# Two PSUM banks exchanged between the second and third chunk of q and k, in a transformer kernel of 22 stages

### Which function is being tuned?

```python
for i in range(DEPTH):                                  # DEPTH = 4
    h = _ln(x, ln1_g[i], ln1_b[i])
    q, k, v = jnp.split(h @ w_qkv[i], 3, axis=-1)
    x = _mha(_heads(q), _heads(k), _heads(v)) @ w_sa_o[i] + b_sa_o[i] + x
    h = _ln(x, ln2_g[i], ln2_b[i])
    q = h @ w_q[i]
    k, v = jnp.split(context @ w_kv[i], 2, axis=-1)
    x = _mha(_heads(q), _heads(k), _heads(v)) @ w_ca_o[i] + b_ca_o[i] + x
    h = _ln(x, ln3_g[i], ln3_b[i])
    x = jax.nn.gelu(h @ w_ff1[i] + b_ff1[i], approximate=False) @ w_ff2[i] + b_ff2[i] + x
```

### Which lines change?

Chunk 1 of q and k goes to o_ps and chunk 2 to y_ps, the other way round than before; chunks 0 and 3 to 7 keep their banks. The waits of TensorE follow the banks: what had to be taken out of y_ps is waited for ahead of chunk 2, what had to be taken out of o_ps ahead of chunk 1. `weigh_values` of the second round, which writes o_ps, waits for chunk 1 to be copied (`qk_count(1)`), and the wait for chunk 2 moves to just before the scores, so that they and chunk 4 (in y_ps) come after it. Only `qk_bank` and the `group` of `attention` on TensorE are changed; VectorE and ScalarE take the bank from `qk_bank` and have the same instructions in the same order.

```diff
         def qk_bank(c):
 
-            return (qk_ps, y_ps, o_ps, qk_ps, y_ps, o_ps, qk_ps, y_ps)[c]
+            return (qk_ps, o_ps, y_ps, qk_ps, y_ps, o_ps, qk_ps, y_ps)[c]
...
                     qk(0)
+                    pe.wait_ge(outT_ready, n + 2)
+                    qk(1)
                     pe.wait_ge(y_taken, y_before + 1)
-                    qk(1)
-                    pe.wait_ge(outT_ready, n + 2)
                     qk(2)
                     pe.wait_ge(act_qk_ready, act_before + b.qk_count(0))
                     qk(3)
 
-                    pe.wait_ge(dve_qk_ready, dve_before + b.qk_count(2))
+                    pe.wait_ge(dve_qk_ready, dve_before + b.qk_count(1))
                     weigh_values(a, n + 1, 2, par)
                     transpose_probs(Q + 4, 4, a.keys)
                     pe.wait_ge(act_qk_ready, act_before + b.qk_count(3))
+                    pe.wait_ge(dve_qk_ready, dve_before + b.qk_count(2))
                     scores(b, n + 4, 4, 1 - par)
```

### Where does the old version spend its time?

How to read it: one execution, slowest core, us unless ns; L and a number is a source line. 1 busy time by engine, 2 the same in 40 slices (tenths; PEclk the granted TensorE clock), 3 DMA queues, 4 the chain that set the end, 5 groups by cost and what they waited for, 6 DMA issues and landing times.

```text
span 2961.0 us, 97196 instructions
## 1 busy us (share of the span) xinstructions
PE 2825.3 (95%) x33408; PEld 2528.0 (85%) x33408; DVE 2047.8 (69%) x5244; ACT 2171.4 (73%) x8512; POOL 1331.7 (45%) x1480
## 2 busy tenths in 40 slices
PE   6999998989999999999999999999899999999998
PEld 5888887777788888888888888888888888888888
DVE  5677766676776777666777766777666766767775
ACT  4777767868867777667777667777577776677775
POOL 3444455535534444454444344444344443444332
PEclk9999999998999999999999999999999999999999
DMA  4000000000000000000000000000000000000000
GB/s 109 1 4 3 0 1 12 0 11 27 18 19 1 22 9 0 26 9 1 22 9 17 9 10 0 30 1 18 17 1 22 9 0 20 15 0 1 2 0 16
DMA packets 39469, 36.42 MB, mean 12 GB/s; under 512 B 13008, under 2 KB 33744, under 8 KB 39088
## 3 DMA queue, kind: packets, MB, share of 16 engines
q1 hardware_dynamic: 39216, 33.14, 4.1%
HBM read 32.09 MB, written 1.05 MB: 11 GB/s over the span
## 4 chain that ended last, share of the span: by engine, by line
PE 84%; DVE 8%; issue 4%; ACT 3%; DVEq 1%; DMA 0%; POOL 0%; ACTq 0%; SPq 0%
PE o_ps L1073 14%; PE score_ps L1048 14%; PE y_ps L1086 12%; PE pT_both L1062 9%; PE qk_ps L1017 5%; PE qk_ps L1019 4%; PE qk_ps L1018 4%; PE y_ps L1017 3%; DVE qkT L790 3%; PE o_ps L1019 2%; PE y_ps L1018 2%; PE o_ps L1017 2%; PE y_ps L1019 2%; PE o_ps L1018 2%; PE y_ps L1281 2%
## 5 line engine op out<-in xcount | busy, mean ns | idle before, releaser
L435 POOL TENSOR_TENSOR probs<-probs,rinv 128x480 f32<-128x480 f32 (+1 forms) x896 | 901.0, 1014 | 1208.3 <-DVE rinv L785 1207.4
L552 ACT ACTIVATE probs<-score_ps,negmax 128x128 f32<-128x128 f32 (+1 forms) x3584 | 1248.0, 375 | 112.4 <-DVE negmax L780 112.4
L552 ACT ACTIVATION_READ_ACCUMULATOR probs<-score_ps,negmax 128x1 f32 x3584 | 787.0, 220 | 0.0
L780 DVE TENSOR_REDUCE negmax<-score_ps 128x4 f32<-128x480 f32 (+1 forms) x896 | 569.7, 668 | 225.8 <-PE score_ps L1048 223.2
L561 ACT ACTIVATE pT<-pT_both 128x1024 f32<-128x1024 f32 (+1 forms) x448 | 461.6, 1030 | 224.0 <-PE pT_both L1062 216.6
L1073 PE MATMUL o_ps<-pT,v_sb 120*64 120x128 f32 (+3 forms) x7168 | 490.4, 279 | 44.6 <-DVE qkT L790 25.4
L1048 PE MATMUL score_ps<-qkT 64*128 64x120 f32 (+3 forms) x7168 | 505.8, 281 | 18.7 <-ACT probs L552 16.0
L1073 PEld LDWEIGHTS o_ps<-pT,v_sb 120*64 120x64 f32 (+3 forms) x7168 | 382.6, 133 | 132.0 <-issue 89.2
L1048 PEld LDWEIGHTS score_ps<-qkT 64*128 64x128 f32 (+1 forms) x7168 | 442.2, 190 | 29.4 <-ACT probs L552 13.1
L1086 PEld LDWEIGHTS y_ps<-wo_sb,outT 128*128 128x128 f32 x3328 | 405.7, 192 | 35.9 <-issue 15.9
L805 DVE COPY outT<-o_ps 128x512 f32<-128x512 f32 (+1 forms) x448 | 305.7, 682 | 168.5 <-PE o_ps L1073 147.6
(11 more groups left out here) (139 smaller groups left out, 5066.1 us busy)
## 6 DMA issues: line engine op xcount, KB each, us to landing
w_raw<-L_xattn_w_qkv SPq DMA_DIRECT2D x12, 512.0 KB, 4.8
w_raw<-L_xattn_w_kv SPq DMA_DIRECT2D x8, 384.0 KB, 5.2
wo_sb<-L_xattn_w_sa_o SPq DMA_DIRECT2D x8, 256.0 KB
w_raw<-L_xattn_w_q SPq DMA_DIRECT2D x4, 512.0 KB, 3.7
wo_sb<-L_xattn_w_ca_o SPq DMA_DIRECT2D x8, 256.0 KB
obias<-out_biases SPq DMA_DIRECT2D x1, 1408.0 KB, 12.0
w_raw<-L_xattn_Wq SPq DMA_DIRECT2D x2, 512.0 KB, 4.3
wo_sb<-L_xattn_Wo SPq DMA_DIRECT2D x4, 256.0 KB
```

Source lines behind the costliest of these rows:

```text
L435: nc.gpsimd.tensor_tensor(p, p, r, ALU.mult).then_inc(probs_ready, 1)
L552: e = nc.scalar.activation(probs[:, q % 4, h, 0:keys], score_bank(q)[:, h, 0:keys], ACT.Exp, bias=negmax[:, q % 4, h:h + 1], accum_out=sum ...
L780: nc.vector.tensor_reduce(negmax[:, q % 4, :], score_bank(q)[:, :, 0:keys], AX.X, ALU.max, negate=True).then_inc(negmax_ready, 1)
```

### How fast was the old version?

| | |
|---|---|
| median of three runs | 2960.59 us |
| time of the profiled execution | 2962.79 us |
| span of the profiled execution | 2961.0 us |
| granted clock of TensorE, mean | 0.991 |
| TensorE, matmuls (PE) | 2825.3 us busy, 95% |
| TensorE, weight loads (PEld) | 2528.0 us, 85% |
| VectorE (DVE) | 2047.8 us, 69% |
| ScalarE (ACT) | 2171.4 us, 73% |
| GpSimd (POOL) | 1331.7 us, 45% |
| chain of work that ended last | PE 84%, DVE 8%, issue 4%, ACT 3% |

### What was predicted before the run?

The prediction took TensorE to bound the kernel, its matmuls busy for 95% of the span. It summed 28.5 - 2 - 2 = 24.5 us saved, 2960.6 - 24.5 = 2936 us, range 2929 to 2946.

### Did it help?

Change in run time: -1.0%.

The kernel after takes 2929.9 us, the median of four runs (2928.36 to 2932.11), beside 2959.68 us for the kernel before in the same count of runs: 29.8 us less, ratio 0.9897, interval 0.9884 to 0.9909. The profiled execution took 2928.36 us, with a span of 2926.6 us beside 2961.0 us, 34.4 us less, at a granted clock of 0.992 beside 0.991. Timed once more beside the experiments it was 2927.06 us against 2963.36 us, ratio 0.9871 (0.9853 to 0.9888).

What follows compares the result with a forecast made beforehand.

Steps and rivals of the forecast that it cites:

- where the stop is and what ends it: At `weigh_values`, once per group: VectorE's second copy ends the 0.27 us stop; with banks swapped, o_ps is free before chunk 3 ends.
- chunk 2 has time: Ahead of the scores: chunk 2 is wanted only after eight-head products and transposes of about 1.7 us, and by chunk 4 later.
- the stop itself: At `weigh_values`, waiting for VectorE's second copy: 104 stops, 28.5 us together, predicted to go away whole.
- the earlier wait for outT: At chunk 1, which needs the copy of o_ps to outT one chunk (0.69 us) earlier: estimated cost 2 us in all.
- the 33 late starts of that copy: Copies of o_ps to outT starting late, 0.58 us on average, 3.4 at most; a few may stop TensorE.
- the strongest way to a loss: At chunk 1: late outT copies in most groups cost 104 stops of 0.4 us, 42 us, giving 2974 us; slower 0.04.
- gains swallowed by later waits: Later waits for ScalarE, together with one more wait ahead of the scores: put at 2 us.
- The two charges of 2 us: One for the earlier outT wait at chunk 1, one for the added scores wait and later ScalarE waits.

### Why was the prediction right, and where its sum was too small?

The prediction was 2936 us with a range of 2929 to 2946, by a saving of 24.5 us. Measured were 2929.9 us and 29.8 us (36.3 us when timed again). Direction and mechanism were right, and three of its terms were mis-sized; the errors all went the same way, towards too small a saving.

**The main cause.** TensorE used to stop once in each of the 104 groups that prepare a next one, because `weigh_values` writes o_ps and o_ps held the chunk of q and k that VectorE copies second. With the two banks exchanged it holds the one copied first, and that copy ends while TensorE still computes chunk 3. From the last matmul of chunk 3 to the first of `weigh_values` it was 0.529 us in the mean and is now 0.208 us: 104 x 0.321 = 33.4 us of the 34.4 us by which the span fell. With the banks exchanged but the old wait back, the kernel took 2964.5 us, ratio 1.0005 to before, and with it back in 48 of the 104 groups 2945.1 us, about halfway between the kernel before (2963.4 us in that set of runs) and the kernel after (2927.1 us).

**Right: where the stop is and what ends it.** The prediction read from the timeline that VectorE's second copy and its release end last, and that the first copy would be in time by 0.4 us. The trace of after has no stop of `weigh_values` for a copy of q and k left.

**Right: chunk 2 has time.** The prediction let the scores alone wait for chunk 2, behind products and transposes that it put at about 1.7 us. In the group shown of the trace of after these take 1.54 us (2013.50 to 2015.04), and over the 104 groups the copy of chunk 2 ends at least 1.4 us before the scores start. The step from the transposes to these scores stayed at 0.069 us in the mean, so the wait ahead of them costs nothing that shows.

**Mis-sized: the stop itself.** The prediction took 28.5 us for the 104 stops, the idle time that the profile gives. That is a sum of two counts, as the list of waits of before shows:

```profile
PE o_ps L1073 <- DVE qkT L790: 25.4, 93, 0.4
...
PEld o_ps L1073 <- DVE qkT L790: 3.1, 11, 0.3
```

In 93 stops it is counted from the modelled end of the last matmul. A matmul of 240 columns is drawn 0.28 us long, but the next one starts 0.11 us after it in a chunk, and `weigh_values` 0.20 us after it where nothing holds it. So an undisturbed start lies about 0.08 us before the end that is drawn: the stop of 0.27 us was one of 0.55 - 0.20 = 0.35 us. From start to start the 93 steps fell by 31.7 us, against 25.4 us of idle time. The other 11 stops are idle time of the weight loads, 3.1 us, and there the steps fell by only 1.7 us. Together that made 33.4 us instead of 28.5. The Trainium skill, Perfetto Trace Analysis, Tensor Engine Instruction (MATMUL, LD_WEIGHTS), says that the end of a matmul is estimated from its size and not observed. The trace agrees in so far as `weigh_values` starts at 2013.50 beside a matmul drawn to 2013.58; where the matmul really ended it can't show.

**Mis-sized: the earlier wait for outT, put at 2 us.** Chunk 1 now wants o_ps, and with it VectorE's copy of o_ps to outT, one chunk earlier. In the trace of after it starts right behind that copy (0.06 us) in 4 of the 104 groups, and the steps into it grew by 0.3 us in sum. The estimate took the 33 late starts of that copy (19.0 us) as a danger, but most of them eat only slack: from the end of the copy to the start of chunk 1 the median over all groups was 0.93 us, and in the trace of before 29 of the 33 late copies still ended at least 0.46 us ahead of that start. The other four, all in the attentions with small heads, are in the same four groups in which the copy now holds chunk 1, so the 0.3 us could be counted in the trace of before. How near the edge is was measured: with that wait moved ahead of chunk 0, 0.8 us earlier, the steps into chunk 0 grew by 16.9 us and the kernel took 2946.6 us. So what the forecast named as the strongest way to a loss, this copy coming late in most groups, did not happen at chunk 1; one chunk further up it came late in 38 of 104 groups and took half of the gain.

**Mis-sized: 2 us for gains swallowed by later waits.** `weigh_values` does wait for ScalarE longer than before, by 3.0 us from start to start in 13 groups, but the next step, from the transposes to the scores, became shorter by 3.0 us in the same groups, and the net is about nothing. The stops count nearly in full: putting 48 of them back cost 16.0 us in the steps, 12.7 us in the span and 18 us in the time.

The two charges of 2 us came to 0.3 us and to about nothing, and 4.9 us were missing from the stop: 24.5 + 2 + 2 + 4.9 = 33.4 us, what the steps into `weigh_values` gave. The two measured savings, 29.8 and 36.3 us, lie on either side of it.

### What carries over to other kernels?

Where a bank is shared by a producer of chunks and the next user waits for it, give that user the bank that is copied out first, and wait for that copy alone; move the wait for the others down to their first reader. Size a stop of TensorE from start to start, against the same step where it is undisturbed, not from the drawn end of a matmul. Before a wait is moved up, count over all groups how long after its release the new place starts: here a slack of 0.93 us in the median hid four groups with none, and the next place up would have given back half of the gain.

### What did the runs show of the hardware?

The release of TensorE by a copy of VectorE cost two different times. In 93 of the 104 stops of before the matmuls started 0.25 us after the end of the copy (0.24 to 0.28, and 0.42 in one). In the other 11 it was 0.055 us, as in this group of the trace of before, where the copy ends at 218.18 and the matmuls start at 218.24:

```profile
217.51 0.67 DVE L790 TENSOR_SCALAR qkT<-o_ps 128x496 f32<-128x496 f32 x1
...
217.89 0.28 PE L1019 MATMUL qk_ps<-c_hi,w_hi 96*128 96x240 f32 x1
...
218.24 1.09 PE L1073 MATMUL o_ps<-pT,v_sb 128*64 128x128 f32 x16
```

By their times the 11 are the groups outside every loop, in which the waits compare with constants; in the 93 they compare with registers, and `weigh_values` has two more such waits behind the one that was released. The trace of before shows where the time goes. Between the end of the copy and the matmuls TensorE's sequencer works, in each of the 93 and in none of the 11, on an instruction of the first of these two waits, which starts 0.04 us after the end of the copy, and on one of the second, which starts 0.13 to 0.17 us after it. In the run with the outT wait ahead of chunk 0, where a matmul follows that wait at once, the start came 0.053 to 0.055 us after the copy in 28 groups inside loops too. So it is the waits that queue behind the released one that take the other 0.19 us, and not the release. A kernel with these waits placed otherwise was not run, so what that would give back is not shown.
